# Five tiles of V ahead of A, and the first probability tiles split in two parts

### What is the reference?

```python
# x: (8, 1024, 512) f32, adj: (8, 1024, 1024) int32; weight, wq, wk: (512, 512)
output = einsum('bni,io->bno', x, weight)          # V
q = einsum('bni,io->bno', x, wq)
k = einsum('bni,io->bno', x, wk)
alpha = einsum('bno,bmo->bnm', q, k)
alpha = maximum(alpha, 0.0) * (adj != 0)
alpha = softmax(alpha, axis=1)
y = x + einsum('bnm,bmo->bno', alpha, output)
return (y - mean(y)) / sqrt(var(y) + 1e-5)         # over the last axis
```

### Which lines change?

Five tiles of V come first, their k steps taken side by side: w and pieces of x_t (columns 0 to 511, 512 to 767, 768 to 1023) are loaded ahead of wk_t and wq_t. A, both halves of the projection, and a sixth tile of V follow, then the scores, then the last two tiles of V. The scaled tiles of V lie in the buffers of A (the first four in the order of mixing) and in the block buffer. The mixing takes the tiles of V in the order 0, 4, 1, 5, 2, 6, 3, 7. The first two probability tiles are split in two parts: rows of tiles 0, 1, 2, 4, 5, 6, then of 3 and 7. Four of the scaling splits of V move into the score groups 2 and 3.

```diff
-    EARLY = 4
+    FRONT = 5
+    EARLY = 6
...
-        v_hi, v_lo = b_hi[:, 0:MT, :], b_lo[:, 0:MT, :]
+        def v_home(m):
+            at = m_order.index(m)
+            return (a_hi[:, at, :], a_lo[:, at, :]) if at < KT else (b_hi[:, at - KT, :], b_lo[:, at - KT, :])
...
-        v_ps = [ps[:, bank, :] for bank in (0, 1, 2, 4, 4, 5, 6, 7)]
+        v_ps = [ps[:, bank, :] for bank in (0, 4, 5, 6, 7, 4, 4, 5)]
...
-        mix_ps = [ps[:, 1 + n % MIX, :] for n in range(MT)]
+        mix_ps = [ps[:, (6, 7, 0, 1)[n % MIX], :] for n in range(MT)]
...
+        piece = (slice(0, BANK), slice(BANK, BANK + BANK // 2), slice(BANK + BANK // 2, N))
+        piece_order = [(k, i) for k in range(KT) for i in (0, 1)] + [(k, 2) for k in range(KT)]
+        def piece_count(k, i):
+            return piece_order.index((k, i)) + 1
...
+        part_order = [(0, 0), (1, 0), (0, 1), (1, 1)]
+        def p_count(n, part=1):
+            return part_order.index((n, part)) + 1 if n < 2 else n + 3
+        def p_part(tensor, part):
+            return tensor.rearrange("p (u i) c -> p u i c", u=2)[:, :, (slice(0, PAIRS - 1), slice(PAIRS - 1, PAIRS))[part], :]
...
             for k in range(KT):
+                sp.dma_start(w_raw[:, k, :], w[tile(k), :]).then_inc(w_loaded[k], DMA)
+                if k == 0:
+                    sp.dma_start(xt_raw[:, 0, right], x_t[tile(0), right]).then_inc(x0_loaded[1], DMA)
+                else:
+                    sp.dma_start(xt_raw[:, k, piece[0]], x_t[tile(k), piece[0]]).then_inc(xt_loaded[k][0], DMA)
+                sp.dma_start(xt_raw[:, k, piece[1]], x_t[tile(k), piece[1]]).then_inc(xt_loaded[k][1], DMA)
+            for k in range(KT):
                 sp.dma_start(wqk_raw[:, 2 * k + 1, :], wk_t[tile(k), :]).then_inc(wk_loaded[k], DMA)
-                if k == 0:
-                    sp.dma_start(wqk_raw[:, 0, D // 2:], wq_t[tile(0), D // 2:]).then_inc(wq0_loaded[1], DMA)
-                else:
-                    sp.dma_start(wqk_raw[:, 2 * k, :], wq_t[tile(k), :]).then_inc(wq_loaded[k], DMA)
-            for h in range(NH):
-                for k in range(KT):
-                    sp.dma_start(xt_raw[:, k, half(h)], x_t[tile(k), half(h)]).then_inc(xt_loaded[h * KT + k], DMA)
-                if h == 0:
-                    sp.dma_start(w_raw, w.rearrange("(k p) e -> p k e", p=P)).then_inc(w_loaded, DMA)
-            sp.wait_ge(xt_split, KT * NH)
+                sp.dma_start(wqk_raw[:, 2 * k, :], wq_t[tile(k), :]).then_inc(wq_loaded[k], DMA)
+            for k in range(KT):
+                sp.dma_start(xt_raw[:, k, piece[2]], x_t[tile(k), piece[2]]).then_inc(xt_loaded[k][2], DMA)
...
+            for k in range(KT - 1):
+                pe.wait_ge(w_hi_done, k + 1)
+                for m in range(FRONT - 1):
+                    if k == 0 and m % 2 == 0:
+                        pe.wait_ge(x0_hi_done, m // 2 + 1)
+                    elif k > 0 and m == 0:
+                        pe.wait_ge(xt_hi_done, piece_count(k, 0) - 1)
+                    pe.matmul(v_ps[m], xt_hi[:, k, tile(m)], w_hi[:, k, :], start=(k == 0), stop=False)
+                pe.wait_ge(w_split, k + 1)
+                for m in range(FRONT - 1):
+                    pe.matmul(v_ps[m], xt_hi[:, k, tile(m)], w_lo[:, k, :], start=False, stop=False)
+                pe.wait_ge(xt_split, piece_count(k, 0))
+                for m in range(FRONT - 1):
+                    pe.matmul(v_ps[m], xt_lo[:, k, tile(m)], w_hi[:, k, :], start=False, stop=False)
+                pe.wait_ge(xt_split, piece_count(k, 1))
+                v_tile(FRONT - 1, k)
+            pe.wait_ge(w_split, KT)
+            pe.wait_ge(xt_split, piece_count(KT - 1, 0))
+            for m in range(FRONT):
+                if m == FRONT - 1:
+                    pe.wait_ge(xt_split, piece_count(KT - 1, 1))
+                v_tile(m, KT - 1).then_inc(v_done, 1)
+            pe.wait_ge(v_stored, 1)
...
-            for m in range(EARLY - 1):
-                make_v(m)
...
+            pe.wait_ge(v_stored, EARLY)
             for m in range(EARLY, MT):
-                if m == EARLY:
-                    pe.wait_ge(v_stored, EARLY)
-                elif m == EARLY + 2:
-                    pe.wait_ge(c11_masked, PAIRS - 1)
-                elif m == EARLY + 3:
-                    pe.wait_ge(c12_done, PAIRS - 1)
                 make_v(m)
             for n in range(MT):
-                pe.wait_ge(p_split, n + 1)
+                pe.wait_ge(p_split, p_count(n, 0))
                 if n >= MIX:
                     pe.wait_ge(summed, n - MIX + 1)
+                elif n < MIX - 1:
+                    pe.wait_ge((c11_masked, c12_done, c21_done)[n], PAIRS - 1)
+                else:
+                    pe.wait_ge(c11_masked, PAIRS)
                 if n == MT - 1:
                     pe.wait_ge(identity_made, 1)
...
                     pe.matmul(mix_ps[n], identity[:, :], x_hi, start=True, stop=False)
                     pe.wait_ge(x_split, 1)
                     pe.matmul(mix_ps[n], identity[:, :], x_lo, start=False, stop=False)
-                for m in range(MT):
+                for i, m in enumerate(m_order):
                     if n == 0:
-                        pe.wait_ge(v_split, m + 1)
+                        pe.wait_ge(v_split, i + 1)
+                    if n < 2 and m == PAIRS - 1:
+                        pe.wait_ge(p_split, p_count(n, 1))
                     mm = passes(mix_ps[n], (p_hi[:, n % 2, m, :], p_lo[:, n % 2, m, :]),
-                                (v_hi[:, m, :], v_lo[:, m, :]), m == 0 and n < MT - 1, m == MT - 1)
+                                v_home(m), i == 0 and n < MT - 1, i == MT - 1)
                 mm.then_inc(mixed, 1)
...
+            def split_p_part(n, part):
+                act.wait_ge(exp_done, MT if part else MT - 2)
+                nc.scalar.copy(p_part(p_hi[:, n, :, :], part), p_part(probs[:, :, tile(n)], part)).then_inc(p_hi_done, 1)
+            act.dma_start(xt_raw[:, 0, left], x_t[tile(0), left]).then_inc(x0_loaded[0], DMA)
...
+                split_w(k)
                 if k > 0:
-                    act.wait_ge(wq_loaded[k], DMA)
-                    nc.scalar.copy(wqk_hi[:, 2 * k, :], wqk_raw[:, 2 * k, :]).then_inc(wqk_hi_done, 1)
-            split_xt(0, 0)
-            split_xt(1, 0)
-            split_a(0)
-            split_xt(2, 0)
-            split_a(1)
-            split_xt(3, 0)
-            split_a(2)
-            split_a(3)
-            act.wait_ge(w_loaded, DMA)
+                    split_xt(k, 0)
+                split_xt(k, 1)
+            split_wqk(0)
+            store_v(0)
+            store_v(1)
+            split_wqk(1)
+            store_v(2)
+            store_v(3)
+            store_v(4)
+            split_wqk(2)
+            split_wqk(3)
             for k in range(KT):
-                split_w(k)
-            for k in range(KT):
-                split_xt(k, 1)
+                split_xt(k, 2)
             split_s(1, 0)
             split_s(1, 1)
             split_s(2, 0)
             split_s(2, 1)
+            for t in range(KT):
+                split_a(t)
+            split_s(3, 0)
+            split_s(3, 1)
+            split_s(4, 0)
+            split_s(4, 1)
...
-            store_v(3)
+            store_v(5)
             store_p1(0)
             split_b(T4, 1)
             store_p5(0)
             for i in range(1, PAIRS):
                 store_p1(i)
                 store_p5(i)
+                if i >= 2:
+                    split_v(m_order[2 * i - 4])
+                    split_v(m_order[2 * i - 3])
                 softmax(2 * i - 2)
                 softmax(2 * i - 1)
             act.wait_ge(p674_done, PAIRS)
-            for m in range(PAIRS - 1):
-                split_v(m)
+            split_p_part(0, 0)
+            split_v(2)
             softmax(MT - 2)
+            split_v(6)
+            split_p_part(1, 0)
             softmax(MT - 1)
-            act.wait_ge(exp_done, MT)
-            split_p(0)
-            for m in range(PAIRS - 1, MT):
-                split_v(m)
-            for n in range(1, MT):
+            split_p_part(0, 1)
+            split_v(3)
+            split_v(7)
+            split_p_part(1, 1)
+            for n in range(2, MT):
...
-            for k in range(KT):
-                dve.wait_ge(wqk_hi_done, max(2 * k, 1))
-                split_wqk(2 * k + 1)
-                if k == 0:
-                    dve.wait_ge(wq0_hi_done, 2)
-                else:
-                    dve.wait_ge(wqk_hi_done, 2 * k + 1)
-                split_wqk(2 * k)
-            split_xt(0, 0)
-            split_xt(1, 0)
-            split_a(0)
-            split_xt(2, 0)
-            split_a(1)
-            split_xt(3, 0)
-            split_a(2)
-            split_a(3)
+            for i, cols in enumerate((left, right)):
+                dve.wait_ge(x0_loaded[i], DMA)
```

(141 more changed lines are left out.)

3 lines of the change are left out of this document (1 added, 2 removed).

### What does the profiler show before the change?

How to read it: one execution, slowest core, us unless ns; L and a number is a source line. 1 busy time by engine, 2 the same in 40 slices (tenths; PEclk the granted TensorE clock), 3 DMA queues, 4 the chain that set the end, 5 groups by cost and what they waited for, 6 DMA issues and landing times.

```text
span 149.7 us, 2163 instructions; the slowest of 8 cores (148.6 to 149.7 us)
## 1 busy us (share of the span) xinstructions
PE 142.4 (95%) x652; PEld 117.5 (78%) x652; DVE 98.1 (66%) x159; ACT 60.5 (40%) x100; POOL 19.0 (13%) x42
## 2 busy tenths in 40 slices
PE   6979999999999999999999999999999999999960
PEld 6958788888888887888888888888888888888840
DVE  0445667999756996977788779895337427528422
ACT  3163839499535371152541438753310220212001
POOL 2000000000000003030110300000031440440621
PEclk9999999999999999999999999999999999999999
DMA  3998992007000000160441615700001412321031
GB/s 119 151 275 219 268 294 79 2 2 275 10 0 0 0 0 0 40 231 15 140 140 18 195 68 139 146 0 2 0 0 70 144 70 72 140 72 70 5 135 70
DMA packets 6443, 13.77 MB, mean 92 GB/s; under 512 B 672, under 2 KB 928, under 8 KB 6432
## 3 DMA queue, kind: packets, MB, share of 16 engines
q1 hardware_dynamic: 6288, 13.50, 30.9%
q10 hardware_dynamic: 144, 0.13, 0.3%
HBM read 11.53 MB, written 2.10 MB: 91 GB/s over the span
## 4 chain that ended last, share of the span: by engine, by line
PE 90%; DMA 5%; DVE 1%; SPq 1%; ACT 1%; issue 0%; DVEq 0%; ACTq 0%
PE ps L278 28%; PE ps L279 28%; PE ps L280 28%; DMA probs<-wq_t 5%; PE ps L306 1%; PE ps L310 1%; PE ps L314 1%; PE ps L328 1%; PE ps L333 1%; PE ps L321 1%; SPq L234 1%; DVE stats L780 0%; DVE xt_raw L901 0%; ACT b_hi L549 0%; ACT xt_raw L628 0%
## 5 line engine op out<-in xcount | busy, mean ns | idle before, releaser
L279 PE MATMUL ps<-b_lo,b_hi 128*128 128x512 f32 x64 | 24.9, 389 | 0.0
L278 PE MATMUL ps<-b_hi 128*128 128x512 f32 x64 | 24.9, 389 | 0.0
L280 PE MATMUL ps<-b_hi,b_lo 128*128 128x512 f32 x64 | 24.9, 389 | 0.0
L746 DVE TENSOR_TENSOR b_lo<-probs,b_hi 128x1024 fp32r<-128x1024 f32 x8 | 9.9, 1236 | 14.6 <-ACT b_hi L537 14.6
L537 ACT CAST b_hi<-probs 128x1024 fp32r<-128x1024 f32 x8 | 8.4, 1047 | 21.3 <-PE ps L280 21.2
L930 POOL TENSOR_TENSOR probs<-xt_raw,probs 128x512 f32<-128x512 f32 x4 | 5.2, 1300 | 77.8 <-ACT probs L510 77.8
L278 PEld LDWEIGHTS ps<-b_hi 128*128 128x128 f32 x64 | 12.0, 188 | 2.5
L280 PEld LDWEIGHTS ps<-b_hi,b_lo 128*128 128x128 f32 x64 | 12.0, 188 | 2.5
L279 PEld LDWEIGHTS ps<-b_lo,b_hi 128*128 128x128 f32 x64 | 12.0, 188 | 2.5
L278 PE MATMUL ps<-b_hi,s_hi 128*128 128x512 f32 x32 | 12.6, 393 | 0.0
L278 PE MATMUL ps<-xt_hi,a_hi 128*128 128x512 f32 x32 | 12.5, 392 | 0.0
(11 more groups left out here) (95 smaller groups left out, 256.5 us busy)
## 6 DMA issues: line engine op xcount, KB each, us to landing
xt_raw<-adj_t SPq DMA_DIRECT2D x8, 512.0 KB, 3.9
xt_raw<-x_t SPq DMA_DIRECT2D x8, 256.0 KB, 12.6
xt_raw<-x SPq DMA_DIRECT2D x8, 256.0 KB, 2.8
out<-xt_raw SPq DMA_DIRECT2D x8, 256.0 KB, 2.0
probs<-wk_t SPq DMA_DIRECT2D x4, 256.0 KB, 6.7
probs<-w SPq DMA_DIRECT2D x1, 1024.0 KB, 14.7
probs<-wq_t SPq DMA_DIRECT2D x3, 256.0 KB, 7.2
probs<-wq_t ACTq DMA_DIRECT2D x1, 128.0 KB, 3.4
```

What stands on the lines that cost most here:

```text
L278: pe.matmul(dst, left[0], right[0], start=first, stop=False, skip_group_check=onto)
L279: pe.matmul(dst, left[0], right[1], start=False, stop=False, skip_group_check=onto)
L280: return pe.matmul(dst, left[1], right[0], start=False, stop=last, skip_group_check=onto)
L746: nc.vector.tensor_tensor(p_lo[:, n % 2, :, :], probs[:, :, tile(n)], p_hi[:, n % 2, :, :].bitcast(F32), ALU.subtract).then_inc(p_split, 1)
```

### How fast was the old version?

| what | value |
|---|---|
| median time | 151.34 us (2 runs, 151.31 to 151.37) |
| profiled execution, its own time | 151.28 us |
| span of its slowest core | 149.7 us (cores: 148.6 to 149.7) |
| TensorE busy | 142.4 us, 95% |
| VectorE busy | 98.1 us, 66% |
| ScalarE busy | 60.5 us, 40% |
| granted TensorE clock, cores | 0.99 to 1.0 |

### What was predicted before the run?

The prediction took the kernel to be bound by TensorE, busy 95% of the span, so only its gaps could change the time. It summed 151.3 - 0.2 (front) + 0.3 (VectorE's list) = 151.4 us, range 150.5 to 152.5.

### Faster or slower?

Slower: a run takes 1.4% more time than it did.

The changed kernel takes 154.07 us (median of 12 runs; the kernel before, run beside it, 151.63 us, median of 10). The ratio is 1.0139, with a 95% interval of 1.0099 to 1.0179: slower by 1.4%, about 2.1 us, and outside the forecast range of 150.5 to 152.5. The medians hold a few executions in a slower state of the chip; the ratio leaves them out. The profiled execution took 153.77 us; its cores' spans are 150.6 to 152.2 us, against 148.6 to 149.7 before.

What follows compares the result with a forecast made beforehand.

Steps and rivals of the forecast that it cites:

- The kernel is bound by TensorE: Whole kernel: TensorE busy 95% of the span, matmul number unchanged, so time can change only through gaps on TensorE.
- The gap before the second k step: Front: the 0.76 us wait for cast weights before TensorE's second step shrinks to roughly 0.5 us, gaining about 0.2.
- the first real matmul stays at 6.33 us: Front: TensorE's start at 6.33 us follows the warm-up matmuls and does not move.
- VectorE's list: Behind the scores: VectorE's operations end at 99.5 us against TensorE's arrival at the seventh tile at 99.3, costing 0.2 to 0.4.
- The two forecast terms: Front gain of 0.2 us and loss of 0.3 us behind the scores, set against 151.3 us.

### Why was the prediction wrong?

The main cause of the 1.4% is that two ends of the kernel became slower: the front, where the loads of X come late because their rows lie 4 KB apart (0.87 us), and the end, where the last store is issued late (0.74 us). The first mixing tile adds 0.48 us. These are medians over the cores; in a third of the executions the slowest core was one with a lower mean clock, and about 0.5 of the 2.1 us hangs on these. The forecast was 151.4 us, no change; measured was a ratio of 1.0139, about 2.1 us.

**The kernel is bound by TensorE, so that its time can change only through gaps on that engine.** Right for the middle: the stretch from the projection to the scores lost nothing, 8.2 us less for 36 matmuls fewer. It missed the last 5 us, where TensorE is done and a chain of small operations and one store runs.

**The gap before the second k step was to shrink: 128 KB more at the old rate are 0.5 us, the longer step gives back 0.68, a gain of about 0.2.** This step failed, and so did the one beside it, that the first real matmul stays at 6.33 us: it went to 6.69 in the median (5.83 to 7.88 on the eight cores). TensorE's waits in the first two steps grew from 0.2 us in the median to 1.3. The gap of 0.76 us was itself that of one core, the slowest; four of the eight cores had none to shrink. The sum took the transfer rate of the two weights (wk_t and wq_t) for w and X. But X's pieces are rows of 2 KB or 1 KB out of rows of 4 KB. When the kernel before was changed in nothing but the source of those loads (the left half of X instead of wq_t), its projection started 1.25 us later, at 19.05 instead of 17.80. When the changed kernel got X as two halves with rows of 2 KB side by side, sizes and order kept, it started at 31.40 instead of 32.27; that run's two other edits lie far behind the projection. And 31.40 is just the old start plus the 60 matmuls put ahead. Taking the 128 KB out of each step, with four tiles of V side by side instead of five, did not help (32.48, about 32.3 without the clock's part). So the row pitch of the source, which was not looked at, cost 0.87 us. Even with contiguous rows the forecast gain of 0.2 us did not come: the waits of the first two steps were then 0.45 us in the median.

Why the pitch matters was not tried; packets were equal in number with and without it (6443 in the one pair, 7068 in the other). The Trainium skill (DMA: Bandwidth & Descriptors, Latency and other measured facts) tells of HBM tensors whose row pitch at large powers of two halves the rate, 207 GB/s at 512 KiB against 103 at 4 MiB, and calls channel aliasing an inference. Pitches of 2 and 4 KB are far below those, and the runs here agree in direction only.

**The clock, not in the sum at all.** In that run with four tiles side by side three cores waited 1.94 to 2.70 us in the front; their granted clock then fell to 1.2 GHz, half of full speed, for some 3 us, and they lost about 1.5 us each. In the run with the 15 idle waits (below) three more did so behind 1.83 to 1.90 us. The changed kernel's own executions of 154.37, 154.47 and 155.01 us have cores of the same low mean clock (0.983 to 0.985). No trace of these was kept, so that the front did it there too is inferred. With X in contiguous rows none of ten executions had such a core.

**VectorE's list was to reach the seventh tile of the first mixing tile at 99.5 us against 99.3 when TensorE is there: 0.2 to 0.4 us.** Right in mechanism and nearly in size: on core 3 the split ended at 105.65 with TensorE due at 105.60, and the matmul began at 105.90. The eight cores lost 0.30 to 0.40 us there, and 0.08 more between that matmul and the next. What was missing is that a wait missed by 0.05 to 0.08 us costs 0.3 or more. In the run with contiguous rows the split of that tile was also put ahead of the last exponential, and the gap was gone; reordering VectorE alone did not help, since ScalarE makes the high part first. But moving work in this list moved most of the loss, 0.2 us and the 0.08 behind it, to the next mixing tile: 0.13 us of the 0.48 came back.

**The end, not in the sum at all.** The new order has seven load issues more on SyncE. The last store was then issued 0.46 us behind ScalarE's last operation instead of 0.08, and its transfer and the closing took 0.36 us more. Seven issues more in the kernel before, with no other change, gave the same 0.46 and an end of 5.87 us; 15 idle waits more in the changed kernel gave 0.08 and 5.08 us. It is the place of the last store in SyncE's program, not its work. On all eight cores of the four kernels with the delay an instruction packet lies in the last 3.5 us, and on none of the four kernels without it. So a fetch of instructions is the likely mechanism; it rests on that coincidence and on the two runs. The Trainium skill (Runtime: NRT & Kernel Launch, Instruction fetch mechanics) says that a sequencer fetches its program in blocks by its own queue and that crossing a boundary is mostly hidden. If this is such a crossing, it was not hidden at the last store: 0.74 us, and the measurement decides.

The two forecast terms nearly cancelled (minus 0.2, plus 0.3), and the range of 2 us was drawn around them alone. With row pitch, order of the tail and padding changed together, the kernel took 1.0028 of the time before (1.0013 to 1.0042), close to the forecast's 151.4 / 151.3. That is not the forecast come true: the front then gave no gain, the last stretch lost 0.35 us, and the end 0.05.

### What carries over to other kernels?

When loads change places, price the new first loads by rows of their own source: tensor, row pitch and row size, not by the rate of what stood there. In a kernel whose main engine is full, look at the two ends as well, before its first and behind its last instruction: instructions added to a queue engine at the start can delay its last store by 0.7 us, and a few idle waits show it at once. Here an engine that arrived 0.05 us ahead of its data paid some 0.3 us, so a list that just fits does not fit. Read a gap on all cores, not on the slowest one alone, and look at each core's clock where a load can come late: the slowest core sets the time.

### What did the runs show of the hardware?

- Loading X first, in 2 KB and 1 KB rows 4 KB apart, with eight cores loading at once: 8.1 to 9.1 MB had come by 8 us in the traces read, where with the weights first, rows side by side, it was 10.2 and 10.8, and with X first but its rows side by side 9.3. In the kernel before, the source alone moved the start of the projection by 1.25 us.
- A stall of SyncE at one place of its program: 0.38 us at the issue, equal on all cores, and 0.36 us behind it in the median, moved away by 15 waits.
- From the end of VectorE's row to the start of the matmul that waits for it 0.25 to 0.35 us pass (105.65 to 105.90; 104.10 to 104.45). Matmuls whose data are ready early start 0.23 us behind the one ahead.
- TensorE's granted clock fell from 2.4 to 1.2 GHz on six cores of two runs, at the end of 1.83 to 2.70 us without a matmul or shortly behind, and that cost about 1.5 us each. On two cores that waited 1.86 and 1.76 us it stayed at 2.4.
